# RWKV-6 layer with a gated FFN: the state products' keys of tiles five to eight transposed by DMA

## The diff under test

In tiles five to eight (`by_dma`) the TensorE transposes and ScalarE's copies of the scaled keys are left out. VectorE writes `sb_ks` in another order (row block, head, token) by four products, one for each head, and SP issues one DMA transpose for each row block. Even blocks go to `sb_ksT`, odd ones to `sb_h1`, which grows from 65 to 128 partitions; its row of ones at partition 64 is written again in each tile that follows such a tile.

```diff
-    sb_h1 = A("sb_h1", [65, T], BF16)
+    sb_h1 = A("sb_h1", [128, T], BF16)
...
+    ks_rows = sb_ks[:].rearrange("p h t -> p (h t)").rearrange(
+        "p (s h t) -> p s h t", s=NST, h=NH)
...
+    d_ks = [S("d_ks0"), S("d_ks1")]
...
+    def ksT(it, t):
+        if by_dma(it) and t % 2:
+            return sb_h1[:].rearrange("p (h t) -> p h t", h=NH)
+        return sb_ksT[:]
...
+        def transpose_ks(it, t):
+            e.wait_ge(v_fac, it + 1)
+            if t >= 2:
+                e.wait_ge(t_ow, 4 * it + t - 1)
+            e.dma_start_transpose(
+                ksT(it, t), ks_rows[:, t].rearrange("p h t -> p (h t)")
+                                  ).then_inc(d_ks[t % 2], 16)
+
         def late_loop(it):
             nxt = it + 1 < N_MT
+            transpose_ks(it, 0)
+            transpose_ks(it, 1)
             if nxt:
                 load_x(it + 1, 2)
                 transpose_xn(it + 1, 0)
             load_res(it, 0)
             load_res(it, 1)
+            transpose_ks(it, 2)
             if nxt:
                 load_x(it + 1, 3)
                 transpose_xn(it + 1, 1)
             transpose_og(it, 0)
+            transpose_ks(it, 3)
...
         def copy_ksT(it, t):
+            if by_dma(it):
+                return
...
             if it:
                 e.wait_ge(t_mt, 4 * it)
+            if it and by_dma(it - 1):
+                e.wait_ge(t_ow, 4 * it)
+                e.memset(sb_h1[64:65, :], 1.0)
+                e.drain()
             e.tensor_tensor(out=flat(sb_x64), in0=flat(sb_q), in1=flat(sb_k),
                             op=ALU.mult).then_inc(v_qk, 1)
...
+            if by_dma(it):
+                for h in range(NH):
+                    i = e.tensor_tensor(
+                        out=ks_rows[:, :, h, :].rearrange(
+                            "p t (c j) -> p t c j", j=CH),
+                        in0=sb_k[:, h, :].rearrange("p (t c j) -> p t c j", c=4,
+                                                    j=CH),
+                        in1=sb_Gs[:, NST * h:NST * h + NST, :].unsqueeze(
+                            3).broadcast_to([128, NST, 4, CH]),
+                        op=ALU.mult)
+                i.then_inc(v_fac, 1)
+                return
             e.tensor_tensor(out=chunks(sb_ks), in0=chunks(sb_k),
                             in1=bcast(sb_Gs[:].rearrange("p b c -> p (b c)")),
                             op=ALU.mult).then_inc(v_fac, 1)
...
         def ks_transpose(it, t):
+            if by_dma(it):
+                return
             if t == 0:
                 e.wait_ge(v_h, NHC * (it + 1))
-            elif it + 1 < N_MT and not by_dma(it):
+            else:
                 e.wait_ge(v_xnT, 4 * (it + 1) + t)
-            else:
-                e.wait_ge(a_ksT, 4 * it + t)
...
             e.wait_ge(v_sel, 4 * it + t + 1)
-            e.wait_ge(a_ksT, 4 * it + t + 1)
+            if by_dma(it):
+                e.wait_ge(d_ks[t % 2], 16 * (2 * (it - XB0) + t // 2 + 1))
+            else:
+                e.wait_ge(a_ksT, 4 * it + t + 1)
...
-                i = e.matmul(pw, sb_ksT[:, h, :],
+                i = e.matmul(pw, ksT(it, t)[:, h, :],
...
             if it == LAST and t == 2:
-                e.wait_ge(a_ksT, 4 * it + 4)
                 e.wait_ge(v_sel, 4 * it + 4)
...
-                             sb_h1[:], start=True, stop=True)
+                             sb_h1[0:65, :], start=True, stop=True)
```

## The computation

```python
xn = layernorm(x)
delta = shift_by_one_token(xn) - xn
x5 = tanh((xn + delta * x0_mu) @ x0_w.T)              # 5 low-rank branches of 32
r_mu, w_mu, k_mu, v_mu, g_mu = einsum(x5, x2_w) + x_bias
r = (xn + delta * r_mu) @ r_w.T                       # 512
w = -exp(tanh((xn + delta * w_mu) @ w_w1.T) @ w_w2.T + w_b2)
k = (xn + delta * k_mu) @ k_w.T                       # 512
v = (xn + delta * v_mu) @ v_w.T                       # 1024
g = (xn + delta * g_mu) @ g_w.T                       # 1024
# 4 heads, DK 128, DV 256, chunks of 32 tokens; wc = cumsum(w) in a chunk
S = S * exp(wc_last) + (k * exp(wc_last - wc)).T @ v  # state, from chunk to chunk
o = (r * exp(wc - w)) @ S_before + masked(qe @ ke.T) @ v + (r*u*k).sum() * v
s = (groupnorm(o) * silu(g)) @ o_w.T
h = silu(xn @ w_gate.T / 127) * (xn @ w_up.T / 127)   # 3072, int weights
out = x + s * silu(h @ w_down.T / 127)
```

## The kernel as it stood

| what | value |
|---|---|
| time, median of 3 runs | 1649.22 us (1648.56 to 1649.30) |
| profiled execution, its own time | 1647.42 us |
| span of its slowest core (core 3) | 1645.8 us (cores: 1641.9 to 1645.8) |
| TensorE (PE) busy | 1612.3 us, 98% |
| VectorE (DVE) busy | 1083.8 us, 66% |
| ScalarE (ACT) busy | 478.7 us, 29% |
| GpSimd (POOL) busy | 205.4 us, 12% |
| mean granted TensorE clock | 0.995 to 0.998 of full speed |
| chain that ended last | PE 85%, DMA 6%, DVE 3% |
| DMA | 309.46 MB, mean 188 GB/s |

### Its profile

How to read it: one execution, slowest core, us unless ns; L and a number is a source line. 1 busy time by engine, 2 the same in 40 slices (tenths; PEclk the granted TensorE clock), 3 DMA queues, 4 the chain that set the end, 5 groups by cost and what they waited for, 6 DMA issues and landing times.

```text
span 1645.8 us, 26968 instructions; the slowest of 8 cores (1641.9 to 1645.8 us)
## 1 busy us (share of the span) xinstructions
PE 1612.3 (98%) x9366; PEld 755.1 (46%) x9366; DVE 1083.8 (66%) x1849; ACT 478.7 (29%) x829; POOL 205.4 (12%) x405
## 2 busy tenths in 40 slices
PE   7999799999999999999999999999999999999998
PEld 3444444445444454444544445444444444444454
DVE  6465765757657586575875658757586485865756
ACT  3143212333224332144211432115321243112421
POOL 3121411113011130110200002000120001100000
PEclk9999999999999999999999999999999999999999
DMA  9999999999799798999438997567855466555413
GB/s 182 176 170 184 213 197 212 195 193 227 142 187 209 190 227 217 209 216 277 157 108 205 222 283 178 151 193 211 264 128 192 140 227 204 142 197 164 155 62 116
DMA packets 106292, 309.46 MB, mean 188 GB/s; under 512 B 38127, under 2 KB 42544, under 8 KB 100784
## 3 DMA queue, kind: packets, MB, share of 16 engines
q0 software_dynamic: 26912, 94.19, 36.4%
q10 hardware_dynamic: 25776, 124.85, 22.7%
q1 hardware_dynamic: 53472, 88.69, 17.1%
HBM read 346.82 MB, written 44.04 MB: 237 GB/s over the span
## 4 chain that ended last, share of the span: by engine, by line
PE 85%; DMA 6%; DVE 3%; issue 1%; DVEq 1%; ACT 1%; POOL 0%; ACTq 0%; SPq 0%; POOLq 0%
PE PB L1392 17%; PE PB L1397 16%; PE PB L1519 10%; PE PB L1531 10%; PE PB L1721 7%; PE PB L1566 6%; PE PB L1698 6%; PE PB L1659 3%; PE PB L1643 3%; DMA sb_gu<-w_gu 3%; DVE sb_xin L1059 2%; DMA sb_wd<-w_fd 1%; PE PB L1429 1%; DMA sb_ogT<-sb_x 1%; ACT sb_k L923 1%
## 5 line engine op out<-in xcount | busy, mean ns | idle before, releaser
L1392 PE MATMUL PB<-sb_xnT,sb_gu 128*128 128x512 bf16 x1536 | 365.8, 381 | 5.5 <-DMA sb_gu<-w_gu 2.4
L1397 PE MATMUL PB<-sb_xnT,sb_gu 128*128 128x512 bf16 x1536 | 362.9, 379 | 0.0
L1059 DVE SCALAR_TENSOR_TENSOR sb_xin<-PB,sb_xb,sb_dT 128x512 bf16<-128x512 f32 x320 | 217.8, 743 | 135.0 <-PE PB L1429 134.3
L798 ACT ACTIVATE sb_scr<-PB 128x512 bf16<-128x512 f32 x192 | 113.8, 597 | 520.7 <-PE PB L1397 497.6
L1397 PEld LDWEIGHTS PB<-sb_xnT,sb_gu 128*128 128x128 bf16 x1536 | 150.4, 98 | 181.5 <-issue 0.6
L1392 PEld LDWEIGHTS PB<-sb_xnT,sb_gu 128*128 128x128 bf16 x1536 | 142.0, 98 | 185.9 <-issue 32.8
L987 DVE SCALAR_TENSOR_TENSOR sb_hall<-PB,sb_scr 128x512 bf16<-128x512 f32 x192 | 131.0, 687 | 121.9 <-ACT sb_scr L798 121.9
L1531 PE MATMUL PB<-sb_wd,sb_hall 128*128 128x512 bf16 x768 | 177.8, 381 | 8.7 <-DMA sb_wd<-w_fd 7.3
L1519 PE MATMUL PB<-sb_wd,sb_hall 128*128 128x512 bf16 x768 | 176.5, 379 | 1.3 <-DMA sb_wd<-w_fd 1.3
L807 ACT ACTIVATE sb_wc<-PB 128x512 bf16<-128x512 f32 x64 | 38.2, 597 | 341.1 <-PE PB L1531 341.1
L1531 PEld LDWEIGHTS PB<-sb_wd,sb_hall 128*128 128x128 bf16 x768 | 74.7, 98 | 98.9 <-issue 12.1
(11 more groups left out here) (164 smaller groups left out, 1680.1 us busy)
## 6 DMA issues: line engine op xcount, KB each, us to landing
sb_gu<-w_gu POOLq DMA_DIRECT2D x106, 512.0 KB, 17.7
sb_gu<-kept_gu ACTq DMA_DIRECT2D x86, 512.0 KB, 5.3
sb_wd<-kept_wd ACTq DMA_DIRECT2D x56, 768.0 KB, 8.1
sb_ring<-kept_ring ACTq DMA_DIRECT2D x34, 1024.0 KB, 7.4
sb_xin<-x SPq DMA_DIRECT2D x48, 512.0 KB, 8.7
kept_gu<-sb_gu SPq DMA_DIRECT2D x24, 512.0 KB, 10.1
sb_ring<-w_g POOLq DMA_DIRECT2D x20, 512.0 KB, 20.3
sb_ring<-w_v POOLq DMA_DIRECT2D x16, 512.0 KB, 15.7
```

The costliest lines, as they stand in the source:

```text
L798: e.activation(out=sb_scr[:, p, :], in_=GB[p][:], func=AF.Silu, bias=0.0, scale=INV127).then_inc(a_silu, 1)
L1059: e.scalar_tensor_tensor(out=sb_xin[:, p, c, :], in0=PM[j][:], scalar=sb_xb[:, n, c:c + 1], in1=sb_dT[:, c, :], op0=ALU.add, op1=ALU.mult) ...
L1392: e.matmul(GB[p][:], sb_gu[:, sl, 0, c, :], sb_xnT[:, c, :], start=(c == 0), stop=(c == NC - 1))
L1397: i = e.matmul(UB[p][:], sb_gu[:, sl, 1, c, :], sb_xnT[:, c, :], start=(c == 0), stop=(c == NC - 1))
```

## On the chip

New time over old: 1.0031, so close to no change.

| what | value |
|---|---|
| time after, median of 20 runs | 1655.63 us |
| time before, median of 20 runs, same chip | 1649.10 us |
| ratio, disturbed runs left out on both sides | 1.0031, 95% interval 1.0018 to 1.0044 (about 5 us slower) |
| profiled execution, its own time | 1654.93 us |
| its cores | 1643.8, 1645.8, 1641.6, 1637.4, 1642.8, 1650.3, 1643.3, 1653.3 us |

Four of the 20 runs on either side took 1707 to 1964 us, after the change with a lower granted clock on one die or both; the medians hold them and the ratio does not.

A forecast was written before the change was run, and what follows sets the result against it. The prediction took TensorE, 98% busy at 2.4 GHz, to bound the kernel where the change acts. Its terms, -3.5 + 1.8 + 0.8 = -0.9 us, gave 1648.3 us, range 1645.2 to 1652.5 us.

The forecast's parts named there:

- The TensorE transposes go, 3.5 us in all: In tiles five to eight, sixteen groups of four key transposes leave TensorE's stream, 0.22 us each, taking off 3.5 us.
- The memset costs about 0.6 us in each of the last three tiles: Ahead of the V mix, VectorE's new memset of 512 columns makes TensorE wait, adding 1.8 us in all.
- VectorE's product of the scaled keys, split in four, costs up to 0.2 us a tile: Ahead of the gate mix, one 2.29 us product becomes four taking 2.50 us, adding 0.8 us over four tiles.
- the sum is -0.9 us, too small to count: Whole kernel: -3.5 + 1.8 + 0.8 = -0.9 us; chance of staying within 0.2% 0.62.
- The sixteen DMA transposes cost nothing: In tiles five to eight, released once keys are scaled or a block or two before use; no wait expected.
- The strongest way to slower: Memset 1.3 us a tile; DMA transpose behind blocked queue holds state product about 1 us in four tiles; 5 us more.
- The chance given to slower: Whole kernel: slower by over 0.2%, chance 0.18.
- the range's upper end: Whole kernel: the slowest time in the predicted range, 1652.5 us.

## Afterwards

### Why the prediction was wrong

The main cause of the slowdown is in tile five: the first two key transposes go out about 4 us behind a 1 MB store of a gate weight from the same queue, and together they delay the core's other transfers. On some of the eight cores the transposed gated output then lands so late that TensorE stands still, 12.7 us on core 7 and 4.2 us on core 5 of the profiled execution. Taking tile five out of the change brought the kernel to 1.0003 of before (interval 0.9971 to 1.0034) with no such wait. The change in tile five alone gave 1.0045 (1.0018 to 1.0072), with waits of 13.5 and 15.4 us. Issuing only that first pair some 14 us later gave 0.9995 (0.9984 to 1.0007), and taking the store, with the cast ahead of it, out of tile five 0.9989 (0.9976 to 1.0003), both without the wait; these two ran on a chip on which the change itself was not timed. The pair took up to 20.9 us to land in the change, at most 9.5 us when issued later and at most 5.9 us without the store.

- *The TensorE transposes go, 3.5 us in all.* Right in size. A tile with everything but the new memset took 197.7 us against 198.4: 0.88 us of transposes less 0.2 us for VectorE's split product, as summed.
- *The memset costs about 0.6 us in each of the last three tiles.* Right in kind, a little small: a tile with the memset alone took about 0.8 us more. The memset itself took 0.48 us on one partition, as the one on 128 partitions took 0.50.
- *VectorE's product of the scaled keys, split in four, costs up to 0.2 us a tile.* Right by the tile length above: 0.88 us less 0.7 us gained. The four took 2.49 us against 2.29 us for the one. TensorE's waits there, 0.27 and 0.20 us, add up to more; the difference is not accounted for.
- *So the sum is -0.9 us, too small to count.* Without the stall the time did stay level (0.9995, interval 0.9984 to 1.0007), but this interval cannot tell -0.9 us from nothing. By the tile lengths a core without a stall gained 0.6 us in tile five (197.7 us against 198.3), kept tile six within 0.1 us, and lost 0.3 us in tile seven and 0.1 us in tile eight: about -0.1 us in all.
- *The sixteen DMA transposes cost nothing: "I expect no wait for them"*, since they are released long before their use. This step failed. TensorE indeed never waited for the keys. But the DMA transposes were put at nothing as if they had the engines to themselves: the step asked when each is needed, not what is in flight when it is issued, nor what stands behind it in SP's queue. What suffers is another transfer, the transpose of the gated output, issued some 48 us later: TensorE waited 12.7 us for it on core 7.
- *The strongest way to slower*, 1654.4 us, named a transpose behind a blocked queue, but as 1 us in each of four tiles at the state product's keys. It came as one wait in one tile, on some cores only, for the gated output: 4.2 and 12.7 us here, up to 18.2 us with only the first pair of tile five by DMA. The chance given to slower, 0.18, and the range's upper end of 1652.5 us were too small for a risk that only one of eight cores has to meet.

The trace before already held the sign that was passed over: on core 3 the DMA engines' busy share is 0.75 from 820 to 1025 us, the stretch with tile five, and 0.65, 0.56 and 0.42 in the three stretches of that length behind it, and SP's store of the gate weight is issued in tile five.

The Trainium skill, "DMA: Bandwidth & Descriptors", section "Issuing engines are not separate DMA queues", says that transfers started by different engines run on the same 16 DMA engines and interleave. The trace agrees: ScalarE's weight loads suffer too, landing in 19.6 us on core 7 where they took 8.0 us on that core before and 6.6 us without the store. The Trainium skill, on the same page, section "Queues, rings and completion order", says that on each DMA engine a queue's descriptors are consumed in ring order. That fits the output transpose, which on core 7 was issued at 995.44 us behind two transposes that had each held SP for over 8 us, and landed 18.24 us later.

What stays open: why the store and the transposes hinder each other, whether they must stand in the same queue (no run parts them), and why only some cores are hit in a given run. How the first delay leads to the late output transpose is argued and not shown: between the two, core 7 moved 405 GB/s for 5 us. Nor does a slow first pair decide it: on core 3 it took 19.3 us and nothing was lost. On seven cores single packets of ScalarE's loads took 4.2 to 7.1 us between 954 and 990 us, on core 2 at most 1.4 us; before, at most 2.6 us. Tile six, where the pair follows a 0.5 MB store of a gate/up weight, shows packets of up to 4.0 us on two cores of the change and no wait for the gated output in any trace; the two runs that stood out with one or two cores over 1660 us, though tile five's first pair was left to TensorE, have no trace.

### What to carry to other kernels

A DMA transpose that is issued early and used late is not free: look at what is in flight when it is issued (here a store), and at every transfer that stands behind it in the same queue. Where an early issue only buys slack that nobody needs, hold it until the store has landed; here, with one extra wait on a semaphore, the kernel took 0.9995 of before. When the metric is the slowest of several cores, weigh a stall by the chance that any of them meets it, and read the spans of all cores, since most of them can keep their time while the metric gets worse.

### What the runs showed of the hardware

- Two DMA transposes of 128x512 bfloat16 (SBUF to SBUF, 128 KB each) that SP issued 4 us behind a 1 MB store from SBUF to HBM, with weight loads going on, took 7.9 to 20.9 us to land, core by core, and the weight loads 8.2 to 19.6 us. Without the store the transposes took 3.6 to 5.9 us, and issued 14 us later 7.2 to 9.5 us.
- Some 25 us after the store had landed, with the third such transpose, x and residual loads in flight, one core moved 58 GB/s over 10 us where another moved 287 GB/s; the packets of SP's queue took 100% of the DMA engines' time there. Single packets of 4 and 8 KB took up to 7.1 us.
- SP was held 8.85 us by the issue of one transpose on core 7; the same issue took 1.19 us on core 0.
- After the idle stretch on core 7 the granted clock was 0.50, and the first 16 matmuls of the output projection took 4.48 us instead of 3.61 (5.59 us on core 5, whose granted clock was 0.50 from 1010 to 1015 us).
- A memset of one partition by 512 columns took 0.48 us, nearly as long as one of 128 partitions by 528 columns (0.50 us).
